# A graph network with a routed feed-forward layer: two small per-row operations moved off GpSimd in the last phase

**Profile.** One profiled execution on the slowest core, in us unless ns is written; L12 is line 12 of the kernel. 1 busy time (PEld: TensorE's weight loads), 2 busy tenths in 40 slices (PEclk: granted clock), 3 DMA queues, 4 the chain that ended last, 5 costly groups with the idle time before them and its releaser, 6 DMA issues.

```text
span 2107.5 us, 43053 instructions
## 1 busy us (share of the span) xinstructions
PE 1983.7 (94%) x14767; PEld 1098.9 (52%) x14773; DVE 1673.1 (79%) x4118; ACT 1019.9 (48%) x1801; POOL 1274.4 (60%) x1396
## 2 busy tenths in 40 slices
PE   6999899997999999999999999998899999999996
PEld 2444444443444444444444444444577777777774
DVE  7678986655777777776888878885699999999985
ACT  4444333333344344443444444554677776777751
POOL 2884116774566666664444444444578888888865
PEclk9999999998999999999999999999999999999999
DMA  6664348984887877864878887765778999899963
GB/s 205 171 169 132 123 139 135 145 126 113 194 195 195 189 202 194 193 191 148 244 245 250 245 250 234 223 219 184 216 165 176 176 186 170 178 179 180 172 100 49
DMA packets 307454, 379.27 MB, mean 180 GB/s; under 512 B 176825, under 2 KB 176999, under 8 KB 307239
## 3 DMA queue, kind: packets, MB, share of 16 engines
q1 hardware_dynamic: 246423, 211.09, 42.2%
q0 software_dynamic: 60816, 165.43, 32.1%
HBM read 175.81 MB, written 165.31 MB: 162 GB/s over the span
## 4 chain that ended last, share of the span: by engine, by line
PE 45%; POOL 24%; issue 12%; DVE 8%; DMA 7%; ACT 4%; SPq 0%; POOLq 0%; DVEq 0%; ACTq 0%
PE psY L580 20%; PE psS L580 18%; DMA w_n<-HH 5%; POOL out_dram L924 4%; POOL node_info L759 4%; POOL X L852 3%; PE psT L1799 2%; POOL zr L915 2%; POOL slot_table L759 2%; POOL G L836 2%; POOL area L836 2%; PE psY L1900 1%; POOL scl L905 1%; DVE R L1495 1%; PE psA L1859 1%
## 5 line engine op out<-in xcount | busy, mean ns | idle before, releaser
L580 PE MATMUL psY<-w_n,HT 128*128 128x512 f16 x1884 | 438.8, 383 | 31.6 <-DVE HT L1369 22.0
L580 PE MATMUL psS<-w_s,HT 128*128 128x512 f16 x1884 | 432.2, 379 | 0.0
L580 PEld LDWEIGHTS psY<-w_n,HT 128*128 128x128 f16 x1884 | 183.1, 99 | 265.2 <-DVE HT L1369 33.2
L1015 ACT ACTIVATE RR<-R 128x512 f32<-128x512 f32 x237 | 149.5, 631 | 311.3 <-DVE R L1495 311.2
L580 PEld LDWEIGHTS psS<-w_s,HT 128*128 128x128 f16 x1884 | 180.3, 98 | 199.4 <-issue 0.5
L868 POOL DMA_INDIRECT y_rows<-YB,poutT x158 | 161.8, 1024 | 197.8 <-DVE YB L1376 162.9
L1386 DVE SCALAR_TENSOR_TENSOR SB<-psS,downs,bias 128x512 f32<-128x512 f32 x237 | 177.7, 750 | 65.6 <-PE psS L580 64.8
L580 PE MATMUL psS<-w_w,raw 128*128 128x512 f16 x948 | 217.5, 379 | 0.8 <-ACT raw L1108 0.8
L861 POOL TENSOR_TENSOR scl<-ssm,halfpow 128x1 f32<-128x1 f32 x158 | 88.9, 562 | 195.0 <-DVE ssm L1513 195.0
L1376 DVE SCALAR_TENSOR_TENSOR YB<-psY,YB 128x512 f16<-128x512 f32 x237 | 162.6, 686 | 50.3 <-ACT YB L982 50.3
L1026 ACT ACTIVATE HH<-RR,scl 128x512 f16<-128x512 f32 x158 | 114.0, 722 | 150.4 <-POOL scl L861 150.4
(11 more groups left out here) (312 smaller groups left out, 4085.0 us busy)
## 6 DMA issues: line engine op xcount, KB each, us to landing
self_rows<-SB SPq DMA_DIRECT2D x236, 256.0 KB, 2.7
Sl<-self_rows SPq DMA_DIRECT2D x158, 256.0 KB
area<-in_x_dram SPq DMA_DIRECT2D x78, 256.0 KB, 4.1
y_rows<-YB SPq DMA_DIRECT2D x78, 256.0 KB
out_dram<-obb SPq DMA_DIRECT2D x78, 256.0 KB, 4.2
raw<-in_L_gnn_W_neigh_dram SPq DMA_DIRECT2D x12, 256.0 KB, 3.4
raw<-in_L_gnn_W_self_dram SPq DMA_DIRECT2D x12, 256.0 KB, 3.8
y_rows<-YB,poutT POOLq DMA_INDIRECT x158
```

The lines of the kernel that those rows point to most:

```text
L580: mm = eng.matmul(acc, lhs[:, a, c, :], w[:, bpart, c, :], start=(c == 0 and n == 0), stop=(stop and c == KC - 1 and n == 2))
L1015: act.activation(RR[i][:, :], R[i][:, :], ACT.Relu).then_inc(s.rr, 1)
```

**Old kernel.**

| | before |
|---|---|
| median of 3 runs | 2106.8 us (2105.93 to 2120.68) |
| profiled execution: its own time | 2109.54 us |
| profiled execution: span | 2107.5 us, granted clock 0.99 |

**Task.**

```python
# _L0_gnn_ref, three layers
h_neigh = segment_sum(h[src], dst, num_segments=n) / deg
rst = relu(h @ W_self[l] + h_neigh @ W_neigh[l] + b[l])
nrm = sqrt(sum(rst * rst, axis=-1, keepdims=True))
h = rst / maximum(nrm, 1e-12)

# _L0_ffn_ref
xn = layer_norm(x, ln_g, ln_b)            # (x - mean) / sqrt(var + 1e-5) * g + b
top_p, top_i = top_k(softmax(xn @ Wg), 2)
conf = top_p / top_p.sum(-1, keepdims=True)
h = gelu(xn @ W1 + b1)                    # of every expert
o = h @ W2 + b2
combined = sum over the two chosen experts of conf * o
return layer_norm(x + combined, out_g, out_b)

# reference: x1 = x, then
x2 = x1 + _L0_gnn_ref(_layernorm(x1), ...)
return x2 + _L0_ffn_ref(_layernorm(x2), ...)
```

**Modification.** In the last phase the floor of the squared norm (`max(ss, 1e-24)`) goes from GpSimd to VectorE, where it follows `flo`, and the addition of eps to the last variance goes from GpSimd to ScalarE, where it follows `xhi` and precedes `gate_tanh` and `gelu`. The instruction that made `-mean` of x2 from its sum is dropped: ScalarE squares `sum - 512 * x2` instead of `x2 - mean`, and the factors of the variance and of the shift take this up. The wait that the dropped instruction had for the group before is now `x2`'s.

```diff
--- before.py
+++ after.py
@@ -253,9 +253,7 @@
     def __init__(self, sem):
         self.out = [sem(f"f3_out{i}") for i in range(2)]
         self.x2 = sem("f3_x2")
-        self.mean = sem("f3_mean")
         self.dev = sem("f3_dev")
-        self.ssf = sem("f3_ssf")
         self.lnv = sem("f3_lnv")
         self.pw = sem("f3_pw")
         self.nb = sem("f3_nb")
@@ -544,7 +542,6 @@
             return v if dt is F32 else v.bitcast(dt)
 
         sumx = lt(2 * GROUP).rearrange("p (i t) -> p i t", i=2)
-        nmean = lt(2 * GROUP).rearrange("p (i t) -> p i t", i=2)
         ssx = lt(2 * GROUP).rearrange("p (i t) -> p i t", i=2)
         vvb = lt(4 * GROUP).rearrange("p (i t two) -> p i t two", i=2, two=2)
         pwb = lt(4 * GROUP).rearrange("p (i t two) -> p i t two", i=2, two=2)
@@ -897,21 +894,15 @@
             def norm3(t):
                 i = t.slot(2)
                 o = t.own
-                pool.wait_ge(s.dv2, (t + 1).n)
-
+                pool.wait_ge(s.ss, (t + 1).n)
                 after(pool, f3.x2, (o + -1).n)
-                pool.tensor_scalar(ssm[:, i:i + 1], ss[:, i:i + 1], 1e-24, None, ALU.max).then_inc(f3.ssf, 1)
-                pool.wait_ge(f3.ssf, o.t + 1)
                 pool.tensor_tensor(scl[:, i:i + 1], ssm[:, i:i + 1], halfpow[:, 1:2], ALU.pow).then_inc(s.sc, 1)
 
             def zr_of(t):
                 t = t.own
                 i = t.slot(2)
-                pool.wait_ge(f3.aggz, (t + 1).n)
+                pool.wait_ge(f3.zv, (t + 1).n)
                 after(pool, f3.o, (t + -1).n)
-                pool.tensor_scalar(zv[:, i:i + 1], zm[:, i, 1:2], ezb[:, t.group % 4, t.place:t.place + 1], None, ALU.add
-                                   ).then_inc(f3.zv, 1)
-                pool.wait_ge(f3.zv, (t + 1).n)
                 pool.tensor_tensor(zr[:, i:i + 1], zv[:, i:i + 1], halfpow[:, 1:2], ALU.pow).then_inc(f3.zr, 1)
 
             def put_out(t):
@@ -1047,17 +1038,17 @@
 
                 i = t.slot(2)
                 act.wait_ge(ph[3].rr, (t + 1).n)
-                after(act, f3.ssf, (t.own + -1).n)
+                after(act, ph[3].ss, (t + -1).n)
                 act.activation(junk[:, :], RR[i][:, :], ACT.Square, accum_out=ss[:, i:i + 1]).then_inc(ph[3].dv2, 1)
 
             def x2_deviations(t):
 
                 t = t.own
                 i, j = t.group % 2, t.place
-                act.wait_ge(f3.mean, (t + 1).n)
+                act.wait_ge(f3.x2, (t + 1).n)
                 after(act, f3.lnv, t.group - 1)
-                act.activation(bmat.rearrange("p c n -> p (c n)"), X2[t.slot(X2_RING)], ACT.Square, bias=nmean[:, i, j:j + 1],
-                               accum_out=ssx[:, i, j:j + 1]).then_inc(f3.dev, 1)
+                act.activation(bmat.rearrange("p c n -> p (c n)"), X2[t.slot(X2_RING)], ACT.Square, bias=sumx[:, i, j:j + 1],
+                               scale=-float(D), accum_out=ssx[:, i, j:j + 1]).then_inc(f3.dev, 1)
 
             def xn(t):
 
@@ -1075,6 +1066,14 @@
                 if t.t >= 2:
                     act.wait_ge(f3.ht[(t + -2).slot(HT_RING)], (t + -2).landed(HT_RING))
                 act.activation(HH[i][:, 0, :], XN[i], ACT.Copy).then_inc(f3.xhi, 1)
+
+            def z_eps(t):
+                t = t.own
+                i = t.slot(2)
+                act.wait_ge(f3.aggz, (t + 1).n)
+                after(act, f3.zr, (t + -1).n)
+                act.activation(zv[:, i:i + 1], zm[:, i, 1:2], ACT.Identity, bias=ezb[:, t.group % 4, t.place:t.place + 1]
+                               ).then_inc(f3.zv, 1)
 
             def gate_tanh(t):
                 t = t.own
@@ -1108,7 +1107,7 @@
                 act.activation(FH[i][:, 0, :], HS[i], ACT.Copy).then_inc(f3.fhi, 1)
 
             run_tiles(T, [(4, lambda t: carry_hi(t, 3)), (-9, fhi), (4, lambda t: relu(t, 3)), (4, sum_squares3), (-8,
-                          weights_in), (3, x2_deviations), (-1, xn), (-1, xhi), (-4, gate_tanh), (-4, gelu)], 2)
+                          weights_in), (3, x2_deviations), (-1, xn), (-1, xhi), (-10, z_eps), (-4, gate_tanh), (-4, gelu)], 2)
 
 
         @block.vector
@@ -1541,16 +1540,15 @@
                 t = t.own
                 dve.wait_ge(s.xg[i], t.landed(2))
                 after(dve, f3.o, (t + (1 - X2_RING)).n)
+                after(dve, f3.dev, GROUP * (t.group - 1))
                 dve.scalar_tensor_tensor(X2[q], RR[i][:, :], scl[:, i:i + 1], X[i][:, :], ALU.mult, ALU.add,
                                          accum_out=sumx[:, t.group % 2, t.place:t.place + 1]).then_inc(f3.x2, 1)
 
-            def x2_mean(t):
-                t = t.own
-                i, j = t.group % 2, t.place
-                dve.wait_ge(f3.x2, (t + 1).n)
-                after(dve, f3.dev, GROUP * (t.group - 1))
-                dve.tensor_scalar(nmean[:, i, j:j + 1], sumx[:, i, j:j + 1], -1.0 / D, None, ALU.mult
-                                  ).then_inc(f3.mean, 1)
+            def norm_floor(t):
+                i = t.slot(2)
+                dve.wait_ge(s.dv2, (t + 1).n)
+                after(dve, s.sc, (t + -1).n)
+                dve.tensor_scalar(ssm[:, i:i + 1], ss[:, i:i + 1], 1e-24, None, ALU.max).then_inc(s.ss, 1)
 
             def group_vars(t):
 
@@ -1561,9 +1559,9 @@
                 i = g % 2
                 dve.wait_ge(f3.dev, (t + 1).n)
                 after(dve, f3.pw, g - 1)
-                dve.tensor_scalar(vvb[:, i, 0:k, 0], ssx[:, i, 0:k], (1.0 + LN_EPS) / (D * LN_UP ** 2),
+                dve.tensor_scalar(vvb[:, i, 0:k, 0], ssx[:, i, 0:k], (1.0 + LN_EPS) / (D ** 3 * LN_UP ** 2),
                                   (LN_EPS / LN_UP) ** 2, ALU.mult, ALU.add)
-                dve.tensor_scalar(vvb[:, i, 0:k, 1], ssx[:, i, 0:k], 1.0 / D, LN_EPS, ALU.mult, ALU.add
+                dve.tensor_scalar(vvb[:, i, 0:k, 1], ssx[:, i, 0:k], 1.0 / D ** 3, LN_EPS, ALU.mult, ALU.add
                                   ).then_inc(f3.lnv, 1)
 
             def group_scales(t):
@@ -1581,7 +1579,8 @@
                                               ALU.mult, ALU.mult))
                 dve.scalar_tensor_tensor(ezb[:, q, 0:k], r2b[:, q, 0:k], downs[:, FINAL:FINAL + 1], r2b[:, q, 0:k],
                                          ALU.mult, ALU.mult)
-                dve.tensor_tensor(nbb[:, i, 0:k], nmean[:, i, 0:k], pwb[:, i, 0:k, 0], ALU.mult).then_inc(f3.nb, 1)
+                dve.scalar_tensor_tensor(nbb[:, i, 0:k], sumx[:, i, 0:k], -1.0 / D, pwb[:, i, 0:k, 0],
+                                         ALU.mult, ALU.mult).then_inc(f3.nb, 1)
 
             def xlo(t):
                 t = t.own
@@ -1697,7 +1696,7 @@
                 sev(late_tile(k, 2), 2)
 
             run_plan(T, [(-9, hs), (-5, confidences), (4, lambda t: carry_lo(t, 3)), (4, lambda t: combine(t, 3)), (3,
-                          x2), (3, x2_mean), (-4, logits), (-9, flo), (2, group_scales), (-4, largest), (6, lambda t:
+                          x2), (-4, logits), (-9, flo), (4, norm_floor), (2, group_scales), (-4, largest), (6, lambda t:
                           one_hot(t, 3)), (-4, largest_index), (-4, gaps), (3, group_vars), (-10, z_stats), (-4, hots),
                           (-10, z_mean_var), (-11, result), (-10, z_gain), (-1, xlo)],
                      [(max(k - LATE_AHEAD, -1) - 3, sev_last, k) for k in range(LATE[2])], run=2)
```

**Effect.** The edit hardly moved the run time (-0.45%).

| | before | changed |
|---|---|---|
| median of 22 runs each | 2106.7 us (2102.48 to 2120.68) | 2097.39 us (2093.23 to 2107.27) |
| ratio, 95% interval | | 0.9955 [0.9944, 0.9965] |
| profiled execution, span | 2107.5 us | 2096.2 us |

A forecast was written before the change was run, and what follows sets the result against it. GpSimd was taken to bound the last phase's steady stretch, with TensorE next: at most 14 us to win, about three quarters expected. 2106.8 - 10.5 = 2096.3 us, range 2088 to 2107, nothing counted for the phase's end.

The forecast's parts named there:

- GpSimd holds everything: Steady stretch of the last phase: the chain of waits is GpSimd's instructions and issue alone, 29.83 us per four-tile group.
- GpSimd would need 26.9 us a group: Last phase's steady stretch: losing floor and eps addition saves GpSimd 2.9 us a group, so it stops being the limit.
- At most 14 us, by TensorE's 28.88 us: Steady stretch: TensorE's busy time per group is the next limit, saving 0.95 us in each of 14.8 groups.
- About three quarters of it: Share of the at most 14 us expected as gain, about 10.5 us, since part of TensorE's wait stays.
- the new wait for ScalarE's sum of squares: In VectorE's order, last phase: claimed to keep part of TensorE's wait; no size of its own given.
- VectorE's uneven step at each group's end: Steady stretch, once per four tiles: claimed to keep part of TensorE's wait; no size of its own given.
- VectorE gives one small instruction and gets another: VectorE in the steady stretch: the swap is of the same kind, so its work stays near 28.5 us a group.
- I count nothing: Phase's end, past 2002 us: no gathers left and not held by GpSimd, so no gain was counted.
- The ring of ScalarE and VectorE: Last phase, 59 tiles: mutual waits costing 0.3 us a tile over 7.46 would end near 2124 us; no separate chance.

**Why the prediction came out right, and which of its terms were off.**

The prediction was 2096.3 us in a range of 2088 to 2107; measured were 2097.39 us, 9.3 us under the 2106.7 of before.

**The main cause.** In the steady stretch of the last phase (1560 to 2002 us) GpSimd's order of work was the limit, by little: 29.84 us for a group of four tiles, where TensorE needs four steps of 7.17 us, 28.7 us. Taking 0.73 us a tile from GpSimd moved the limit to VectorE's order at 29.10 us. 0.74 us times about 15 groups is the gain, 10.9 us of the 11.3 between the two profiled executions. The runs show it from several sides: putting two instructions of the same form back on GpSimd alone, with all else as changed, brought the group back to 29.67 us; moving only the two instructions, with VectorE's instruction for the mean of x2 kept, gave 29.16 us and a ratio of 0.9962 [0.9948, 0.9976]; dropping that instruction alone gave no gain but a loss, 30.14 us and 1.0024 [1.0009, 1.0040].

**"GpSimd holds everything".** Right: the chain of waits of 30 us of that stretch held no other engine before, and in the changed kernel VectorE and ScalarE hold it.

**"GpSimd would need 26.9 us a group".** Too low by half a microsecond or a little more, without effect, as that is still under 29.10. It is busy 372.79 of 442 us, 24.5 us a group of 29.10 (372.79 / 442 x 29.10), and its waits for VectorE and ScalarE in the stretch, 20.4 and 4.6 us, are 1.65 us a group of 15.2 groups. So it is occupied for about 27.5 us, or 27.8 if the 16 waits for VectorE stand in place of the 0.3 us of issue that its other loads of `X` have. The two instructions left, and others became longer: where they lie in time relative to VectorE's bears on that (last section). GpSimd's costliest lines of the stretch, before (busy us, mean ns, idle before):

```profile
L924 POOL DMA_INDIRECT out_dram<-raw,poutT x60 | 115.7, 1929 | 11.0 <-issue 11.0
L852 POOL DMA_INDIRECT X<-in_x_dram,pinT x60 | 60.7, 1012 | 18.3 <-issue 18.3
L915 POOL TENSOR_TENSOR zr<-zv,halfpow 128x1 f32<-128x1 f32 x59 | 49.4, 837 | 4.9
...
L836 POOL DMA_INDIRECT G<-y_rows,srcT x30 | 32.5, 1085 | 9.2 <-issue 9.2
...
L912 POOL TENSOR_SCALAR zv<-zm,w_n 128x1 f32<-128x1 f32 x59 | 18.8, 319 | 0.5
L903 POOL TENSOR_SCALAR ssm<-ss 128x1 f32<-128x1 f32 x59 | 18.4, 312 | 1.7
```

and in the changed kernel, where the gather of `G` takes 1824 ns instead of 1085 and the write of the result 1771 instead of 1929:

```profile
L915 POOL DMA_INDIRECT out_dram<-raw,poutT x61 | 108.0, 1771 | 11.4 <-issue 11.4
L849 POOL DMA_INDIRECT X<-in_x_dram,pinT x61 | 66.4, 1088 | 34.1 <-DVE area L1544 20.4 <-issue 13.7
L833 POOL DMA_INDIRECT G<-y_rows,srcT x30 | 54.7, 1824 | 9.2 <-issue 9.2
```

**"At most 14 us, by TensorE's 28.88 us".** The bound was reckoned from TensorE's busy time; its steps show 28.7 us, so the bound was 17 us ((29.84 - 28.68) x 14.8). With the floor later in VectorE's order a group of 28.65 us was reached, TensorE being busy all of the stretch.

**"About three quarters of it".** It was 0.74 us of the 0.95 that the prediction had as the most, but of the true 1.16 less than two thirds. So the size came out partly by luck: the bound was too small and the fraction, a judgement, too large. Of the two reasons that it gave, the new wait for ScalarE's sum of squares is the one that the runs show. The floor stood right where that sum arrives, and this cost at least 0.45 us a group: with the floor a few small instructions later and nothing else changed, the group fell from 29.10 to 28.65 us and TensorE's wait vanished. VectorE's uneven step at each group's end, the other reason, was still there in that run and did not hold TensorE up.

**"VectorE gives one small instruction and gets another".** Right in size: 430.98 / 442 x 29.10 = 28.4 us a group, from 28.5. In VectorE's order the two aren't alike: the mean's instruction took 0.17 us a tile, and the floor 0.06 and, with the mean's gone, 0.12 us of waiting for the sum. So the wait took most of what was saved, and keeping the mean's instruction cost only 0.06 us a group with GpSimd relieved. With GpSimd as limit its removal cost 0.30 us. VectorE's order sets the time even where there is no floor in it: with the mean's instruction kept and eps alone moved, the group took 28.98 us, 0.3 over TensorE's, and with the floor alone moved 29.22.

**"I count nothing" in the tail.** It held 0.4 us (one profiled execution of each): after the last tile the addition and the power of GpSimd stand in the chain, and the addition is 0.30 us on ScalarE instead of 0.73.

**The ring of ScalarE and VectorE**, each waiting for the other, that could have made it slower did not form. ScalarE's addition ahead of the gelu took 0.28 us a tile, and TensorE's weight loads waited 3.3 us in all for the gelu between 1500 and 2050 us, where it had been 3.1.

What the prediction did not ask is whether all three parts are needed. They are not: moving eps alone to ScalarE gave 0.9951 [0.9932, 0.9971] and moving the floor alone 0.9966 [0.9948, 0.9984], as each takes 1.4 to 1.5 us a group out of GpSimd's order, more than the 0.74 us up to VectorE's.

**What to carry to other kernels.**

Where three engines lie within 5% of one another, as here with 29.84, 29.10 and 28.7 us a group, a relief of one is worth only a part of its size: reckon the gain as the distance to the next limit, from that engine's own steps and not from its busy share, and expect two reliefs of the same engine not to add up. Busy shares didn't name the limit here: in the stretch TensorE and VectorE were busy 427.88 and 422.07 of 442 us, and GpSimd, which held them up, 382.77. An instruction that goes to an engine with little room belongs where its input has long arrived; 0.1 us of waiting in each tile is not seen in a list of waits, but in the chain. Work taken from an engine that isn't the limit can cost time: dropping one small instruction of VectorE's made GpSimd's own 0.3 us a group longer, with other of its instructions meeting VectorE's.

**What the runs showed of the hardware.**

GpSimd's instructions grow longer when they meet a VectorE instruction with two operands in SBUF. In the changed kernel's stretch 1560 to 2002 us the issue of a gather took 1.04 us in all 14 cases that met no long instruction of that kind, and 1.78 to 1.85 us in the 45 that met `x2` (0.73 us, reads `RR` and `X`) and `flo` (0.67 us). One of each (start us, us, what):

```profile
1783.26 0.67 DVE L1482 SCALAR_TENSOR_TENSOR G<-psA,G 1x512 f16<-1x512 f32 x1
1783.30 1.04 POOL L833 DMA_INDIRECT area<-y_rows,srcT  x1 [0.31 <-issue]
...
1791.75 0.73 DVE L1544 SCALAR_TENSOR_TENSOR area<-RR,scl,X 128x512 f32<-128x512 f32 x1
1791.77 1.81 POOL L833 DMA_INDIRECT G<-y_rows,srcT  x1 [0.30 <-issue]
...
1792.56 0.67 DVE L1664 TENSOR_TENSOR raw<-raw 128x512 f16<-128x512 f32 x1
```

VectorE's L1482 beside the first has one operand in PSUM. The result's write took 1.63 to 1.67 us with the subtraction of `xlo` begun 0.5 us or more ahead, and 2.02 to 2.14 us with it begun 0.1 or 0.2 us ahead. The scale's power took 0.58 to 0.62 us, and 0.88 to 0.97 us when the last sum of the result (L1692) had begun 0.2 or 0.3 us ahead; begun 0.1 or 0.2 us behind, it changed nothing (0.58 to 0.59 us). So a GpSimd instruction waits for such an instruction of VectorE's that has begun before it. It also waits for a second one that follows closely: with the mean's instruction dropped alone, the addition of eps (0.30 us otherwise) took 1.03 or 1.04 us in all 13 cases that began while `x2` ran, and one of them ended 0.10 us after the `flo` that follows `x2`. For the small instructions the order of the starts decides; for the gather it doesn't quite, as those that began up to 0.03 us ahead of `x2` took their 1.8 us all the same.

VectorE's instructions hardly grew. `x2`, begun 0.02 or 0.03 us after GpSimd's addition in the kernel before, took 0.77 or 0.78 us instead of 0.73, and the last sum of the result took its 0.75 us also when it had begun 0.15 us after a power of GpSimd.

The Trainium skill, page "SBUF — State Buffer", section "SBUF: two separate sides", states this as an exclusive lock of a port pair that VectorE and GpSimd share, taken also by a VectorE instruction with two SBUF inputs against a GpSimd instruction that reads SBUF. By that section the one that starts first has the pair for its whole instruction and blocks the other fully. The traces of this case agree on GpSimd's side, with the 1.04 and 1.78 to 1.85 us above. On VectorE's side they show a delay of 0.05 us at most where GpSimd had begun first.
